# Where the merged score units stand among 38, and a masked maximum of four heads in two VectorE instructions

## The chip, the core and the metric

One core of a Trainium2 chip runs the whole program. The time is that of one execution on the device, in microseconds (us). Three runs of the kernel before took 2074.87 to 2077.82 us, with a median of 2076.77 us. TensorE (PE in the profile, PEld for its weight loads), VectorE (DVE), ScalarE (ACT), GpSimd (POOL) and the DMA queues (SP issues most transfers) run side by side, each in the order of its own list, and hand work to each other through semaphores.

## The reference

The input is 8 sequences of 1024 rows with 256 values. It passes a feed-forward block with 4-bit quantization, causal attention with 16 heads of 16 values, and the same feed-forward block again:

```
x = x + 0.5 * ffn(layernorm(x))
x = x + attention(layernorm(x))     # logits = q k^T / 4, masked above the diagonal,
                                    # attn = exp(logits - max) / sum, out = attn v
x = x + 0.5 * ffn(layernorm(x))
```

The change concerns the maximum over each row of masked logits, which must be known before the exponential.

## The kernel before, in words

Attention works on groups of four heads, 4 groups for each of 8 sequences, so 32 groups one after another. Each group runs through ten steps (`STEPS`, 0 to 9). In a step, TensorE computes scores with keys on the partitions for the four heads, into two pairs of PSUM banks (`hT_ps` and `av_ps`), ScalarE takes their exponentials, and TensorE multiplies those of the step before by the values (`values`, 8 matmuls of 512 columns, into the first bank of `gu_ps`). These scores have the row's maximum already taken off, because q and k carry it as extra rows.

That maximum comes from a second computation of the same scores, with queries on the partitions, cut into 38 units. A unit is `(h0, per, t, c, w)`: heads `h0` on, `per` of them, query tile `t` of 128 rows, key chunk `c`, and `w` columns for each head. A unit fills one PSUM bank. Where a tile's last chunk is short, several heads share the bank: two heads of 256 columns, or all four of 128 columns. There are 6 such units, called `several`: `per` is 4 for t = 0 and for t = 4's second chunk, and 2 for t = 1 and for t = 5's second chunk. The other 32 have one head, with 512 or 384 columns.

TensorE computes a unit (`max_unit`, L1319) and VectorE reduces it (`reduce_unit`). Where the unit touches the diagonal, `reduce_unit` issues for each head one custom instruction (L1334) that adds the mask and takes the maximum, followed by an instruction that reads the accumulator out. Otherwise it is one plain `tensor_reduce` (L1339). In this text u0 to u37 are the units by their place in `UNITS`, whatever they hold.

Units are dealt to the steps of other groups by their number alone. Steps 5 to 9 of a group carry u0 to u18 of the group two later, and steps 0 to 4 carry u19 to u37 of the group one later: u0 to u3 in step 5, u4 to u7 in step 6, u8 to u12 in step 7, u13 and u14 in step 8, u15 to u18 in step 9, u19 to u22 in step 0, u23 to u26 in step 1, u27 to u29 in step 2, u30 to u33 in step 3 and u34 to u37 in step 4. Within a step they stand between the score matmuls, and the last mostly behind `values`. They rotate through three banks: gu_ps's second and third and xd_ps. `bank_free` makes TensorE wait, before it writes a bank, until VectorE has read what stood there, so a unit waits for the one three entries before it. At the end of step 5 stands one more entry in the rotation: the transposition of the finished maxima (`turn_max`, L1663), whose bank is given back by `m_lo` (L1861), which VectorE runs behind u4. `finish_max` (L1855) is what VectorE does first in step 5: it reduces `part_max` to `row_max`. The first unit of each group waits for it, through `mx`, since it overwrites `part_max`.

The lines that set the order are these:

```
        several = [u for u in UNITS if u[1] > 1]
        single = [u for u in UNITS if u[1] == 1]
        SEVERAL_AT = (6, 13, 18, 23, 29, 35)
        UNITS = [(several if at in SEVERAL_AT else single).pop(0) for at in range(NU)]
```

The first 16 units of the first group are computed in the last two chunks of the q, k, v projection (`HEAD_PLAN`), and the rest of the first group's units and the first 19 of the second's at the start of attention, with nothing between them (`FIRST`).

Of the kernel before, what the change touches and what calls it, by code (L numbers as in the profile page):

```python
# [9 lines left out]
ALU = mybir.AluOpType  # L10
ACT = mybir.ActivationFunctionType
AX = mybir.AxisListType

P = 128
# [12 lines left out]
CHUNK = 512  # L27
# [11 lines left out]
GROUP = 4  # L39
# [28 lines left out]
def build(nc, x_in, wq_in, wk_in, wv_in, wo_in, wg_in, wu_in, wd_in, y_out):  # L68
    V, S, G, T = nc.vector, nc.scalar, nc.gpsimd, nc.tensor
    top = ExitStack()  # L70
    with top:
        def sem(name):
            return top.enter_context(nc.semaphore(name))

        def sb(ctx, name, shape, dt):
            return ctx.enter_context(nc.sbuf_tensor(name, shape, dt))
# [26 lines left out]
        mask_qk = sb(top, "mask_qk", [P, CHUNK], F32)  # L103
# [14 lines left out]
        part_max = sb(top, "part_max", [P, GROUP, SEQ_TILES, 2], F32)  # L118
# [453 lines left out]
        def feed_forward(phase, store, begin=None, end=None, parts=0):  # L572
# [5 lines left out]
            with ExitStack() as ctx:  # L578
# [72 lines left out]
                with nc.Block() as block:  # L651
# [360 lines left out]
        att_sem = {n: sem(f"att_{n}") for n in  # L1012
                   ("cleared smax masked reduced mx mT m_hi m_lo m_stored scoresA scoresB probsA probsB diag taken causal pv "
                    "o_sb o_sent sums o_packed inverse inverse_sent inverse_spread o_loaded ao filled").split()}
# [275 lines left out]

        UNITS = []
        for t in range(SEQ_TILES):
            for c in range(1 + t // 4):
                w = min(CHUNK, (t + 1) * P - c * CHUNK)
                per = CHUNK // w
                UNITS += [(h, per, t, c, w) for h in range(0, GROUP, per)]
        NU = len(UNITS)
        several = [u for u in UNITS if u[1] > 1]
        single = [u for u in UNITS if u[1] == 1]
        SEVERAL_AT = (6, 13, 18, 23, 29, 35)  # L1300
        UNITS = [(several if at in SEVERAL_AT else single).pop(0) for at in range(NU)]

        def once(eng, name, n, k):

            value = n + k
            if isinstance(value, int) and value <= 0:
                return
            eng.wait_ge(att_sem[name], value)
# [4 lines left out]
        def max_unit(pe, b, g, u, ps):  # L1313

            qs, ks, _ = ring[g % RING]
            h0, per, t, c, w = UNITS[u]
            out = ps[:, 0:per * w].rearrange("p (h w) -> p h w", h=per)
# [6 lines left out]
        def reduce_unit(dve, b, g, u, ps):  # L1324
            n = b * GROUPS + g
            h0, per, t, c, w = UNITS[u]
            if u == 0:
                once(dve, "mx", n, 0)
            once(dve, "smax", n * NU, u + 1)
            if c == t // 4:  # L1330

                dve.nop(nofuse=True)
                for e in range(per):
                    last = V.tensor_tensor_reduce(  # L1334
                        out=ps[:, e * w:(e + 1) * w], in0=ps[:, e * w:(e + 1) * w],
                        in1=mask_qk[:, CHUNK - w:CHUNK], scale=1.0, scalar=MASKED, op0=ALU.add, op1=ALU.max,
                        accum_out=part_max[:, h0 + e, t, c:c + 1])
            else:
                last = V.tensor_reduce(part_max[:, h0:h0 + per, t, c],  # L1339
                                       ps[:, 0:per * w].rearrange("p (h w) -> p h w", h=per),  # L1340
                                       AX.X, ALU.max)
            last.then_inc(att_sem["reduced"], 1)
# [21 lines left out]
        def head_reduced(dve, c, where):  # L1364

            for u in head_at.get((c, where), ()):
                reduce_unit(dve, 0, 0, u, head_bank(u))
# [66 lines left out]
        def attention():  # L1434
# [145 lines left out]
            with ExitStack() as ctx:  # L1580
# [24 lines left out]
                with nc.Block() as block:  # L1605
# [240 lines left out]
                    def _(dve):  # L1846
# [17 lines left out]
                        for e, (kind, g, *which) in enumerate(FIRST):  # L1864
                            if kind == "unit":
                                reduce_unit(dve, 0, g, *which, turn_ps[e % BANKS])
                            if (kind, g, *which) == ("unit", 0, NU - 1):
                                finish_max(0, 0)
                            if (kind, g, *which) == ("unit", 1, 3):
                                m_lo(0, 0, turn_ps[first_bank_of["turn_max", 0]])  # L1870

                        def group(b, g, last):
                            prev, nxt = before(b, g), later(b, g, 1, last)
                            for i in range(NS):
                                units = [(later(b, g, ahead, last), u, turn_ps[bank_of["unit", ahead, u]])
                                         for ahead, u in units_of[i] if later(b, g, ahead, last)]
                                if i == MAX_STEP and nxt:
                                    finish_max(*nxt)
                                for of, u, ps in units[:1]:
                                    reduce_unit(dve, *of, u, ps)  # L1880
                                if i == MAX_STEP + 1 and nxt:
                                    m_lo(*nxt, max_bank)
                                for of, u, ps in units[1:]:
                                    reduce_unit(dve, *of, u, ps)
                                if i == MAX_STEP + 2 and prev:
                                    one_over(dve, *prev)
# [37 lines left out]
```

## Time and profile before

| | |
|---|---|
| median of three runs | 2076.77 us |
| the profiled execution's own time | 2076.77 us |
| its span | 2074.9 us |
| PE busy | 2001.1 us (96%) |
| DVE busy | 1872.2 us (90%) |
| ACT busy | 1288.2 us (62%) |
| POOL busy | 1035.5 us (50%) |
| mean granted TensorE clock | 0.992 |

The busy times are means over stages with different limits. TensorE's is no measure of how full it is: matmuls overlap, and a matmul's row lasts longer than the time until the next one may start. Attention lies between about 650 and 1550 us of the span. In the lists of instructions, a number in square brackets at the end of a row is the idle time of that engine before the instruction, with what ended it.

### The profile page before, as it was taken

What the parts mean: (1) busy time and instruction counts of PE and PEld (TensorE: products, weight loads), DVE (VectorE), ACT (ScalarE), POOL (GpSimd) and SP (SyncE); (2) the same over time, 40 slices, a digit from 0 to 9 for tenths busy, and PEclk for the clock granted to TensorE, in tenths of its full rate; (3) what the DMA queues carried; (4) which work ended last, traced back from release to release, by engine and by line L of the source; (5) the groups of instructions that cost most, each with busy time, mean ns of one, the idle gap of its engine ahead of it and who ended that gap; (6) DMA issues with size and microseconds to landing.
All of it is one profiled execution on the core that took longest, in us unless ns stands there. A gap on an engine that the chain in (4) does not pass through costs nothing. (4 is left out here: it accounts for less than half of the span.)

```text
span 2074.9 us, 44137 instructions
## 1 busy us (share of the span) xinstructions
PE 2001.1 (96%) x13467; PEld 1316.7 (63%) x13467; DVE 1872.2 (90%) x4691; ACT 1288.2 (62%) x2171; POOL 1035.5 (50%) x1645
## 2 busy tenths in 40 slices
PE   4999999999998999999999999999998899999999
PEld 3888888888884333333333333333337788888888
DVE  7999999998988899999999999999946899999997
ACT  5454545544763677877777777777785345455553
POOL 5888888885655011111111111111111688888885
PEclk9999999999998899999999999999999999999999
DMA  6000000002685544444554445555326000000000
GB/s 217 10 0 0 0 0 0 0 1 83 231 259 160 119 130 133 137 136 137 146 141 128 137 136 135 132 146 146 112 75 215 6 16 20 20 20 20 15 21 26
DMA packets 134840, 185.02 MB, mean 89 GB/s; under 512 B 24928, under 2 KB 76512, under 8 KB 134368
## 3 DMA queue, kind: packets, MB, share of 16 engines
q1 hardware_dynamic: 132000, 182.11, 30.1%
q8 instruction: 75, 1.23, 0.2%
q10 hardware_dynamic: 2688, 1.05, 0.2%
q14 instruction: 77, 0.63, 0.1%
HBM read 113.90 MB, written 85.98 MB: 96 GB/s over the span
## 5 line engine op out<-in xcount | busy, mean ns | idle before, releaser
L1334 DVE CUSTOM_DVE_ANT_0 gu_ps<-gu_ps,mask_qk 128x512 f32<-128x512 f32 (+3 forms) x676 | 334.4, 530 | 52.4 <-PE gu_ps L1319 44.3
L1833 POOL TENSOR_SCALAR_AFFINE_SELECT diag_scores<-diag_scores 128x256 f32<-128x256 f32 (+1 forms) x192 | 94.6, 493 | 561.3 <-ACT diag_scores L1796 557.1
L1798 ACT ACTIVATE probs<-hT_ps 128x512 f32<-128x512 f32 (+3 forms) x320 | 273.6, 855 | 127.7 <-PE hT_ps L1678 70.8
L1319 PE MATMUL gu_ps<-k_stack,q_stack 96*128 96x512 bf16 (+3 forms) x1031 | 317.2, 340 | 9.8 <-DVE part_max L1334 3.7
L1697 PE MATMUL gu_ps<-probs,v_group 128*17 128x512 f32 (+3 forms) x3072 | 310.0, 491 | 2.5 <-ACT probs L1803 1.3
L928 PE MATMUL gu_ps<-wguT_hi,ffn_xT_hi 128*128 128x512 f32 (+1 forms) x768 | 310.1, 404 | 1.1 <-DVE ffn_xT_lo L697 1.1
L928 PE MATMUL gu_ps<-wguT_hi,ffn_xT_lo 128*128 128x512 f32 (+1 forms) x768 | 289.3, 377 | 0.0
L928 PE MATMUL gu_ps<-wguT_lo,ffn_xT_hi 128*128 128x512 f32 (+1 forms) x768 | 288.8, 376 | 0.0
L912 ACT ACTIVATE ffn_z<-xs,ffn_shift,ffn_rstd 128x256 f32 (+1 forms) x128 | 76.9, 601 | 323.1 <-POOL ffn_shift L779 323.0
L1798 ACT ACTIVATE probs<-av_ps 128x512 f32<-128x512 f32 (+3 forms) x320 | 275.3, 860 | 0.9 <-PE av_ps L1678 0.9
L1319 PEld LDWEIGHTS gu_ps<-k_stack,q_stack 96*128 96x128 bf16 x1031 | 94.0, 97 | 275.4 <-DVE part_max L1334 172.6
L1339 DVE TENSOR_REDUCE part_max<-gu_ps 128x1 f32<-128x512 f32 x355 | 231.9, 683 | 11.4 <-PE gu_ps L1319 11.3
L1673 PE MATMUL hT_ps<-q_stack,k_stack 98*128 98x512 bf16 (+3 forms) x768 | 229.4, 329 | 1.0 <-ACT probs L1798 0.9
L795 POOL TENSOR_TENSOR ffn_hq<-ffn_g_h,ffn_nscale 128x704 f32<-128x704 f32 (+1 forms) x256 | 210.5, 844 | 6.4 <-PE hT_ps L944 3.3
L935 PE MATMUL xd_ps<-wdT_hi,ffn_hT_hi 128*128 128x256 f32 x630 | 187.3, 297 | 9.0 <-DVE ffn_hT_lo L658 4.0
L1673 PE MATMUL av_ps<-q_stack,k_stack 98*128 98x512 bf16 (+3 forms) x768 | 194.0, 327 | 1.6 <-ACT probs L1798 1.3
L850 POOL TENSOR_TENSOR ffn_v_h<-ffn_h,ffn_rec 128x704 f32<-128x704 f32 x128 | 178.2, 1392 | 15.9 <-DVE ffn_rec L749 6.5
L935 PE MATMUL xd_ps<-wdT_hi,ffn_hT_lo 128*128 128x256 f32 x630 | 177.5, 282 | 0.0
L935 PE MATMUL xd_ps<-wdT_lo,ffn_hT_hi 128*128 128x256 f32 x630 | 177.4, 282 | 0.0
L1334 DVE CUSTOM_DVE_ANT_0 xd_ps<-xd_ps,mask_qk 128x128 f32<-128x128 f32 (+3 forms) x348 | 161.3, 494 | 5.8 <-PE xd_ps L1319 5.8
L928 PEld LDWEIGHTS gu_ps<-wguT_hi,ffn_xT_lo 128*128 128x128 f32 x768 | 144.4, 188 | 22.2
L928 PEld LDWEIGHTS gu_ps<-wguT_hi,ffn_xT_hi 128*128 128x128 f32 x768 | 144.9, 189 | 20.2 <-DVE ffn_xT_lo L697 1.8
(218 smaller groups left out, 4913.5 us busy)
## 6 DMA issues: line engine op xcount, KB each, us to landing
q_stack<-q_parts SPq DMA_DIRECT2D x192, 128.0 KB, 3.3
k_stack<-k_parts SPq DMA_DIRECT2D x192, 128.0 KB, 3.4
o_all<-o_sb SPq DMA_DIRECT2D x64, 256.0 KB
q_parts<-qkv_parts SPq DMA_DIRECT2D x32, 384.0 KB, 2.7
k_parts<-qkv_parts SPq DMA_DIRECT2D x32, 384.0 KB, 2.7
v_ones<-qkv_vst SPq DMA_DIRECT2D x16, 544.0 KB, 3.9
v_group<-v_ones SPq DMA_DIRECT2D x32, 272.0 KB, 4.3
xs<-in_L_attn_x SPq DMA_DIRECT2D x8, 1024.0 KB, 8.4
```

The lines of the kernel that those rows point to most:

```text
L795: last = G.tensor_tensor(blocks(hq[:, to:to + n]), blocks(g_h[:, of:of + n]), spread(nscale[:, par, of // BLK:(of + n) // BLK]), ALU.mult)
L850: G.tensor_tensor(blocks(v_h[:, par, :]), blocks(h[:]), spread(rec[:, OF_H]), ALU.mult).then_inc(s["v_h"], 1)
L912: S.activation(z[:, 1 - par, :], x_tile(i + 5), ACT.Identity, bias=shift[:], scale=rstd[:]).then_inc(s["z"], 1)
L928: last = T.matmul(gu_ps[:, n, 0:cols.stop - cols.start], x[:, buf, k * P:(k + 1) * P], w[:, k, cols], start=k == 0 and m == 0, stop=k == K ...
L935: T.matmul(to, x[:, k * P:(k + 1) * P], w[:, k, :], start=k == 0 and n == 0, stop=False)
L1319: mm = T.matmul(out[:, e, :], qs[0:STACK, h0 + e, t * P:(t + 1) * P], ks[0:STACK, h0 + e, c * CHUNK:c * CHUNK + w], start=True, stop=True)
L1334: last = V.tensor_tensor_reduce(out=ps[:, e * w:(e + 1) * w], in0=ps[:, e * w:(e + 1) * w], in1=mask_qk[:, CHUNK - w:CHUNK], scale=1.0, sc ...
L1339: last = V.tensor_reduce(part_max[:, h0:h0 + per, t, c], ps[:, 0:per * w].rearrange("p (h w) -> p h w", h=per), AX.X, ALU.max)
L1673: mm = T.matmul(scores[pair][:, e, at:at + w], ks[0:STACK_MAX, h, t * P:(t + 1) * P], qs[0:STACK_MAX, h, (j + 1) * CHUNK - w:(j + 1) * CHUNK],
L1697: mm = T.matmul(o_ps[h * VPAD:h * VPAD + VCOLS, CHUNK - w:CHUNK], vs[:, t, h, :], probs[:, h // 2, i % 2, h % 2, at:at + w], start=first, ...
L1798: S.activation(probs[:, pair, i % 2, :, first:w], scores[pair][:, :, first:w], ACT.Exp, scale=DH ** -0.5).then_inc(s[pr], 1)
L1833: G.affine_select(out=block_of, in_=block_of, compare_op=ALU.is_ge, fill=MASKED, base=0, pattern=[[0, 2], [0, count], [1, P]], channel_mul ...
```

## The change

Two edits. The four lines that spread the merged units over the list are gone, so that the units stand in the order in which the loops make them: u0 is the four-head unit of t = 0, u1 and u2 the two-head units of t = 1, u15 the four-head unit of t = 4, u20 and u21 the two-head units of t = 5. And a unit with all four heads is reduced otherwise: one `tensor_tensor` adds the mask to all 512 columns in PSUM, a semaphore is waited for, and one `tensor_reduce` takes the four maxima. Units with two heads or one keep the custom instruction.

```
@@ -1295,10 +1295,6 @@
                 UNITS += [(h, per, t, c, w) for h in range(0, GROUP, per)]
         NU = len(UNITS)
-        several = [u for u in UNITS if u[1] > 1]
-        single = [u for u in UNITS if u[1] == 1]
-        SEVERAL_AT = (6, 13, 18, 23, 29, 35)
-        UNITS = [(several if at in SEVERAL_AT else single).pop(0) for at in range(NU)]
@@ -1327,7 +1323,14 @@
             once(dve, "smax", n * NU, u + 1)
-            if c == t // 4:
+            if per == GROUP:
+
+                out = ps[:, :].rearrange("p (h w) -> p h w", h=per)
+                V.tensor_tensor(out, out, mask_qk[:, CHUNK - w:CHUNK].unsqueeze(1)
+                                .broadcast_to([P, per, w]), ALU.add).then_inc(att_sem["masked"], 1)
+                once(dve, "masked", n * 2, t // 4 + 1)
+                last = V.tensor_reduce(part_max[:, :, t, c], out, AX.X, ALU.max)
+            elif c == t // 4:
```

VectorE's list at the start of step 5, before. ISA is the custom instruction or its accumulator read; `row_max` is `finish_max`, `mT` is `m_lo`:

```order
L1855 TENSOR_REDUCE row_max<-part_max 128x32 [waits att_mT,att_reduced]
L1334 ISA gu_ps,part_max<-gu_ps,mask_qk 128x384 [waits att_mx,att_smax]
L1334 ISA part_max 128x1
L1334 ISA xd_ps,part_max<-xd_ps,mask_qk 128x384 [waits att_smax]
L1334 ISA part_max 128x1
L1334 ISA gu_ps,part_max<-gu_ps,mask_qk 128x384 [waits att_smax]
L1334 ISA part_max 128x1
L1334 ISA gu_ps,part_max<-gu_ps,mask_qk 128x384 [waits att_smax]
L1334 ISA part_max 128x1
L1334 ISA gu_ps,part_max<-gu_ps,mask_qk 128x512 [waits att_smax]
L1334 ISA part_max 128x1
L1861 TENSOR_TENSOR mT<-xd_ps,mT 32x128 [waits att_m_hi]
```

The same place in the changed kernel:

```order
L1858 TENSOR_REDUCE row_max<-part_max 128x32 [waits att_mT,att_reduced]
L1329 TENSOR_TENSOR gu_ps<-gu_ps,mask_qk 128x512 [waits att_smax,att_mx]
L1332 TENSOR_REDUCE part_max<-gu_ps 128x4 [waits att_masked]
L1337 ISA xd_ps,part_max<-xd_ps,mask_qk 128x256 [waits att_smax]
L1337 ISA part_max 128x1
L1337 ISA xd_ps,part_max<-xd_ps,mask_qk 128x256
L1337 ISA part_max 128x1
L1337 ISA gu_ps,part_max<-gu_ps,mask_qk 128x256 [waits att_smax]
L1337 ISA part_max 128x1
L1337 ISA gu_ps,part_max<-gu_ps,mask_qk 128x256
L1337 ISA part_max 128x1
L1337 ISA gu_ps,part_max<-gu_ps,mask_qk 128x384 [waits att_smax]
```

Behind `row_max` there stood four one-head units of 384 columns. Now there stand a four-head unit, two two-head units and one unit of 384 columns.

VectorE's list in step 9 and the start of step 0 (u15 to u20), before:

```order
L1339 TENSOR_REDUCE part_max<-xd_ps 128x1 [waits att_smax]
L1339 TENSOR_REDUCE part_max<-gu_ps 128x1 [waits att_smax] x2
L1334 ISA xd_ps,part_max<-xd_ps,mask_qk 128x256 [waits att_smax]
L1334 ISA part_max 128x1
L1334 ISA xd_ps,part_max<-xd_ps,mask_qk 128x256
L1334 ISA part_max 128x1
L1339 TENSOR_REDUCE part_max<-gu_ps 128x1 [waits att_smax] x2
```

And in the changed kernel:

```order
L1329 TENSOR_TENSOR xd_ps<-xd_ps,mask_qk 128x512 [waits att_smax]
L1332 TENSOR_REDUCE part_max<-xd_ps 128x4 [waits att_masked]
L1342 TENSOR_REDUCE part_max<-gu_ps 128x1 [waits att_smax] x2
L1342 TENSOR_REDUCE part_max<-xd_ps 128x1 [waits att_smax]
L1342 TENSOR_REDUCE part_max<-gu_ps 128x1 [waits att_smax]
L1337 ISA gu_ps,part_max<-gu_ps,mask_qk 128x256 [waits att_smax]
```

The first of these units, u15, was a plain reduction and is now the second four-head unit. The two-head unit that stood fourth is gone from here, and u20 is a two-head unit instead of a plain reduction.

## Rows read from the trace of the kernel before

**Rows 1.** Windows: us, then busy us (instructions) by engine, granted clock, DMA
```profile
900.00:1500.00 600.00, 595.50 (x4439) 228.78 (x4440) 548.28 (x1790) 470.20 (x756) 91.42 (x151) 1.00 0.49 136
```

**Rows 2.** Waits, 800 to 1700 us: waiting, releaser, total us, times, longest us
```profile
PEld gu_ps L1319 <- DVE part_max L1334: 139.2, 262, 0.9
```

**Rows 3.** VectorE in order of time, around 800 us: start, duration, instruction
```profile
780.30 0.22 DVE L1855 TENSOR_REDUCE row_max<-part_max 128x32 f32<-128x64 f32 x1
...
808.02 0.22 DVE L1855 TENSOR_REDUCE row_max<-part_max 128x32 f32<-128x64 f32 x1
```

**Rows 4.** TensorE in order of time, steps 5 and 6
```profile
1225.89 0.29 PE L1663 MATMUL xd_ps<-ident,row_max 128*32 128x128 f32 x1
...
1226.41 0.39 PE L1319 MATMUL gu_ps<-k_stack,q_stack 96*128 96x512 bf16 x1
...
1226.92 0.39 PE L1319 MATMUL gu_ps<-k_stack,q_stack 96*128 96x512 bf16 x1
...
1227.89 0.40 PE L1319 MATMUL xd_ps<-k_stack,q_stack 96*128 96x128 bf16 x4
1228.22 1.05 PE L1697 MATMUL gu_ps<-probs,v_group 128*17 128x512 f32 x8
```

**Rows 5.** TensorE's weight load of u6, same stretch
```profile
1227.89 0.23 PEld L1319 LDWEIGHTS xd_ps<-k_stack,q_stack 96*128 96x128 bf16 x4 [0.42 <-DVE mT L1861]
```

**Rows 6.** VectorE in order of time, steps 5 and 6
```profile
1224.30 0.22 DVE L1855 TENSOR_REDUCE row_max<-part_max 128x32 f32<-128x64 f32 x1
1224.70 0.57 DVE L1334 CUSTOM_DVE_ANT_0 gu_ps<-gu_ps,mask_qk 128x384 f32<-128x384 f32 x1 [0.17 <-DVE row_max L1855]
...
1225.69 0.14 DVE L1334 DVE_READ_ACCUMULATOR2_ANT part_max<- 128x1 f32 x1
...
1226.21 0.14 DVE L1334 DVE_READ_ACCUMULATOR2_ANT part_max<- 128x1 f32 x1
...
1226.73 0.14 DVE L1334 DVE_READ_ACCUMULATOR2_ANT part_max<- 128x1 f32 x1
1226.94 0.70 DVE L1334 CUSTOM_DVE_ANT_0 gu_ps<-gu_ps,mask_qk 128x512 f32<-128x512 f32 x1
...
1227.56 0.27 DVE L1861 TENSOR_TENSOR mT<-xd_ps,mT 32x128 bf16<-32x128 f32 x1
...
1228.65 0.33 DVE L1334 CUSTOM_DVE_ANT_0 xd_ps<-xd_ps,mask_qk 128x128 f32<-128x128 f32 x1
...
1228.90 0.33 DVE L1334 CUSTOM_DVE_ANT_0 xd_ps<-xd_ps,mask_qk 128x128 f32<-128x128 f32 x1
```

**Rows 7.** VectorE in order of time, weight preparation at the program's start
```profile
22.71 0.68 DVE L302 SCALAR_TENSOR_TENSOR qkv_z<-hT_ps,k_stack 128x512 f32<-128x512 f32 x1
23.42 0.69 DVE L305 SCALAR_TENSOR_TENSOR k_stack<-hT_ps,qkv_z 128x512 f32<-128x512 f32 x1
```

**Rows 8.** VectorE in order of time, steps 9 and 0
```profile
1235.35 0.69 DVE L1339 TENSOR_REDUCE part_max<-xd_ps 128x1 f32<-128x512 f32 x1
1235.95 1.28 DVE L1339 TENSOR_REDUCE part_max<-gu_ps 128x1 f32<-128x512 f32 x2
...
1237.78 0.47 DVE L1334 CUSTOM_DVE_ANT_0 xd_ps<-xd_ps,mask_qk 128x256 f32<-128x256 f32 x1
...
1238.16 1.28 DVE L1339 TENSOR_REDUCE part_max<-gu_ps 128x1 f32<-128x512 f32 x2
```

**Rows 9.** TensorE in order of time, start of step 0
```profile
1237.39 0.38 PE L1319 MATMUL gu_ps<-k_stack,q_stack 96*128 96x512 bf16 x1
...
1237.89 0.38 PE L1319 MATMUL gu_ps<-k_stack,q_stack 96*128 96x512 bf16 x1
```

**Rows 10.** VectorE's groups by shape: count, busy us, mean ns, idle before
```profile
L1334 DVE CUSTOM_DVE_ANT_0 gu_ps<-gu_ps,mask_qk 128x128 f32<-128x128 f32 x132 | 34.6, 323 | 0.8 <-PE xd_ps L1319 0.3 <-PE gu_ps L1319 0.3
...
L325 DVE TENSOR_TENSOR xs<-k_stack,w_neg_scale 128x512 f32<-128x512 f32 x3 | 2.9, 956 | 0.1
```

**Rows 11.** Windows, start of attention
```profile
660.00:670.00 10.00, 7.63 (x17) 1.51 (x16) 9.32 (x32) 0.25 (x1) 5.92 (x2) 0.50 0.44 94
```

## The prediction

> **What bounds the kernel now.** I read the windows first. Over 600 us in the middle of attention TensorE shows 99% busy and VectorE 91% [rows 1]. Neither number names the limit: matmuls overlap, and 9% of idle VectorE may be a pause TensorE sat through or one that cost nothing. So I went to the waits. The largest one on TensorE's side is a unit's weight load that waits for VectorE's masked reductions: 139.2 us in 262 cases [rows 2]. Part of that is only apparent, since a load that follows the value matmuls, 1.05 us long [rows 4], shows as idle while the array works. What is real has to be read in order of time.
>
> There a group lasts 27.7 us: the same row_max instruction starts at 780.30 and again at 808.02 us [rows 3], 27.72 by the printed digits. I take the stretch in [rows 4 to 6] for all groups. In steps 0 to 4 TensorE has nearly no gap, so it sets the pace there. In steps 5 and 6 it meets VectorE. There row_max starts at 1224.30 and cannot start sooner, since it needs u37, which TensorE computes only behind the values of step 4. The first unit then starts at 1224.70 [rows 6], and every entry of TensorE that follows runs right behind a release:
>
> - The transposition starts at 1225.89 [rows 4]. Its bank was released by u1, whose accumulator read ended at 1225.69 + 0.14 = 1225.83 [rows 6].
> - u4 starts at 1226.41. u2 ended at 1226.21 + 0.14 = 1226.35.
> - u5 starts at 1226.92. u3 ended at 1226.73 + 0.14 = 1226.87.
> - u6 starts at 1227.89. m_lo ended at 1227.56 + 0.27 = 1227.83. The load was idle for 0.42 us [rows 5].
>
> So the release takes about 0.05 us, and there is no slack from row_max to u6. Whatever is added to VectorE's work on u0 to u3 delays TensorE by the same amount.
>
> **The prices on VectorE**, as the distance from one start to the next:
>
> - A 384-column unit: 1226.21 − 1225.69 = 0.52 (two neighbouring reads in [rows 6]).
> - A plain reduction of 512 columns: 0.60 (1235.35 to 1235.95 in [rows 8]), finished after 0.69.
> - A two-head unit: two custom instructions at 0.38 each (1237.78 to 1238.16 in [rows 8]), so 0.77, with its accumulator read ended 0.14 later, 0.91 after its start.
> - A four-head unit before: four at 0.25 (1228.65 to 1228.90 in [rows 6]), so 1.00.
> - A four-head unit after does not occur in the trace. The nearest pair is two instructions of 512 columns on PSUM operands, the second waiting by semaphore for the first: 22.71 to 23.42 is 0.71, of which 0.68 is the first itself [rows 7]. I take 0.69 + 0.03 for the masking, then 0.60 until the next start: 1.32, and 0.72 + 0.69 = 1.41 until it is finished. Work is added: 0.32 us for each of two units in a group.
>
> Bounds for this price. Below: if the two overlapped as independent ones do, 0.60 + 0.60 = 1.20. Above: a wait of 0.17 as behind row_max [rows 6] and a masking of 0.956 us, the slowest tensor_tensor of that size (L325 in [rows 10]), give 1.32 + 0.14 + 0.27 = 1.73. I take 1.32 because the pair of [rows 7] has the same width, the same PSUM source and the same kind of wait.
>
> A rule that speaks for the change must be weighed here. By their durations, the eight instructions of a four-head unit sum to 4 × (0.323 + 0.14) = 1.85 us [rows 6, 10], against 1.38 for the new two. But the trace starts the next one 0.25 us after the last, although 0.33 + 0.14 = 0.47 were due, so they overlap and the sum of busy times is not their price. The Trainium skill, VectorE: DVE Perf Modes, section Rules for kernel authors, says to keep down the number of chained VectorE operations rather than the number of semaphores, since each drains the pipe anyway. By that rule a four-head unit would get 0.47 us cheaper. The trace does not agree for these instructions; the result it would give is the second rival.
>
> **Steps 5 and 6 after the change.** I keep 1224.70 as the start of u0.
>
> - u0 (four heads): next start at 1226.02.
> - u1 (two heads): next start at 1226.79, finished at 1226.93. The transposition can start at 1226.98, 1.09 later than now.
> - u2 (two heads): next start at 1227.56, finished at 1227.70. u4 can start at 1227.75, 1.34 later.
> - u3 (384 columns): finished at 1228.22. u5 starts at 1228.27, 1.35 later.
> - u4 is now 384 columns wide. VectorE can begin it 0.5 us after TensorE did (1226.41 to 1226.94 now, [rows 4, 6], less 0.05 for its width), at 1228.22. m_lo follows 0.52 later and ends at 1229.0, against 1227.83: 1.17 later.
> - u6 starts at 1229.05, 1.16 later. It is a single 384-column matmul instead of four of 128 columns, 0.06 us less before the values. These start at 1229.32 against 1228.22 [rows 4], 1.10 later, and u7 behind them moves by as much.
>
> VectorE has by then caught up. u5 is read from 1229.0 and u6 from 1229.5, done by 1230.1, while u7 reaches TensorE only at 1228.22 + 1.0 + 1.1 = 1230.3. So no backlog passes on, and step 7 starts shifted by 1.10 us and otherwise as before. Two of its reductions become masked ones, which costs little (a masked 512 reaches its accumulator read after 0.62, [rows 6]).
>
> **Steps 9 and 0.** u15 starts at 1235.35 [rows 8] and becomes the second four-head unit. u16 then starts at 1236.67 instead of 1235.95 and is finished at 1237.36, u17 at 1237.96. u19, which waits for u16 and starts at 1237.39 now [rows 9], moves by 0.02. u20 waits for u17 and moves from 1237.89 to 1238.01, by 0.12. u18 is now plain, 0.17 us cheaper than the two heads that stood there, and the units behind find their banks free. Cost: 0.12 us.
>
> **Steps 1 to 4** lose four-head and two-head units. VectorE gets lighter there by 1.00 + 2 × 0.77 − 3 × 0.60 = 0.7 us, and that is worth nothing, because TensorE sets the pace and the last unit, u37, still comes behind the values. TensorE's columns stay the same over a group; they only move.
>
> **Sum.** Steps 5 to 9 carry units for the group two later, so 30 of the 32 groups have them: 30 × (1.10 + 0.12) = 36.6 us. At the start of attention VectorE is the limit with nothing beside it (93% busy, [rows 11]). The units from u16 of the first group to u18 of the second are of the same kinds as before, so only the two dearer four-head units count, 2 × 0.32 = 0.6. The projection's end gets one four-head and one two-head unit in place of two plain ones, 1.32 + 0.77 − 1.20 = 0.9, and 0.3 for the dearer other one; about half of that lies in VectorE's pauses: 0.6. Together 37.8 us. The profiled execution took 2076.77 us around a span of 2074.9, and that is also the median of the three, so 2076.8 + 37.8 = 2114.6, about 2115 us.
>
> With the lower price (and u0 starting 0.14 us sooner, since the pause behind row_max might be the custom instruction's own) step 5 costs 1.10 − 0.12 − 0.14 = 0.84 and step 9 nothing: 25 us, 2102. With the upper price, 0.41 more in both places: 30 × 2.04 + 1 = 62 us, 2139.
>
> **Rivals.**
>
> 1. No change (2077). VectorE's 9% of idle time takes the added work. For it: its total grows by 0.64 us in a group, and 51.7 of 600 us idle [rows 1] is 2.4 us in each 27.7. Against it: the idle time lies in steps 0 to 4 and 8, and the added work in step 5, with no slack from row_max to u6 [rows 4 to 6]. It would need releases that come about 1 us before TensorE asks for them.
> 2. Faster. The place is step 6, where the load of u6 is idle for 0.42 us until m_lo ends [rows 5]. If the two-instruction form were as cheap as the busy sums say, VectorE could be ahead there and this wait would fall away: 30 × 0.42 = 12.6 us, about 2064 us. It decides only if u0 to u2 take no more on VectorE than the 3 × 0.52 = 1.56 us they take now. Against it: the two two-head units alone are 1.54, so even a free u0 would do no better than now.
> 3. Much slower. TensorE's granted clock was 0.50, its 1.2 GHz level, at the start of attention, when it waited for VectorE unit after unit [rows 11]. It is 1.00 in the steady part [rows 1]. If the longer waits in steps 5 and 6 brought the clock down for about 3 us of TensorE's work in each group, 3 us more would be spent there: 30 × (1.22 + 3) = 127 us, about 2204 us. Against it: TensorE would still work three quarters of step 5.
>
> **Chances.** Forecast 0.87, no change 0.05, faster 0.04, clock 0.04. What can be told from no change in this kernel is about 0.2%, 4 us. Everything between 2081 and 2139 belongs to the forecast. The range for 8 in 10 is 2098 to 2130: it leaves out most of the upper bound's last 9 us, which need two unlikely prices at once, and goes 4 us under the lower sum for slack that the rounding of 0.05 us steps hides. Slower by over 0.2%: 0.90 (forecast and clock, less 0.01 for a forecast that came out tiny). Within 0.2%: 0.06. Faster: 0.04.
>
> **What the changed profile would show.** A group's period of 28.9 to 29.0 us. A tensor_tensor of 128x512 with about 0.69 us, followed by its reduction 0.03 us after its end. The transposition 1.1 us later behind row_max than its present 1.59 us. Weight loads of u4 and u5 that wait for the custom reductions (L1337). VectorE's start-to-start of a plain reduction still 0.60. If the period is the same, my reading of the slack in step 5 is wrong. If the transposition comes 0.6 us later instead of 1.1, the two-head units were cheaper behind each other than I take them. If the loss is in step 0 or 1, the backlog after u15 did pass on.

## The result and the profile after

The changed kernel took 2110.34 us (median of 4 runs, 2107.82 to 2112.45) against 2077.30 us for the kernel before in the same comparisons. The ratio is 1.016, with a 95% interval of 1.0144 to 1.0176. It is 33 us slower. The prediction was 2115 us in a range of 2098 to 2130, slower with a chance of 0.90.

The profiled execution took 2113.86 us, 3.5 us above the median, and its span is 2112.1 us, 37.2 us longer than the one before. The page shows what changed in the totals, and how little they say:

```profile
PE 2017.9 (96%) x13467; PEld 1317.1 (62%) x13467; DVE 1892.3 (90%) x4307; ACT 1283.9 (61%) x2171; POOL 1037.6 (49%) x1645
```

VectorE has 384 instructions fewer (4307 against 4691), and its busy time rose by 20 us. Its share is 90% as before. In the same 600 us as in [rows 1]:

```profile
900.00:1500.00 600.00, 581.05 (x4258) 217.32 (x4258) 540.64 (x1478) 451.06 (x729) 89.02 (x147) 1.00 0.49 132
```

TensorE is down from 595.5 to 581.1 us and VectorE from 548.3 to 540.6: fewer groups fit into the same time, and both engines stand idle for more of it. The granted clock is 1.00, so the third rival did not happen.

The period is read from row_max, as in [rows 3]. VectorE in order of time, changed kernel (start, duration, instruction; 816.00 to 844.80 is one period, 700.69 and 1566.06 are the second and the last of 32):

```profile
700.69 0.22 DVE L1858 TENSOR_REDUCE row_max<-part_max 128x32 f32<-128x64 f32 x1
...
816.00 0.22 DVE L1858 TENSOR_REDUCE row_max<-part_max 128x32 f32<-128x64 f32 x1
...
844.80 0.22 DVE L1858 TENSOR_REDUCE row_max<-part_max 128x32 f32<-128x64 f32 x1
...
1566.06 0.22 DVE L1858 TENSOR_REDUCE row_max<-part_max 128x32 f32<-128x64 f32 x1
```

The kernel before, for the same two ends:

```profile
697.14 0.22 DVE L1855 TENSOR_REDUCE row_max<-part_max 128x32 f32<-128x64 f32 x1
...
1529.75 0.22 DVE L1855 TENSOR_REDUCE row_max<-part_max 128x32 f32<-128x64 f32 x1
```

A group now takes 28.79 us and took 27.72 (the distance that nearly all neighbours have, here and wherever a period is given below; a few are some tenths longer, and one of the changed kernel's is 1.4 us longer). Over the 30 periods from the second row_max to the last, that is 865.4 − 832.6 = 32.8 us, which is all of the median's 33. The rest of the span's difference is 4.3 us that lie ahead of the first unit's reduction, where nothing was changed (between 40 and 100 us the granted clock was 0.91 in this execution and 1.00 in the one of the kernel before), −0.8 us from there to the second row_max, and +0.9 us behind the last.

Here is step 5 after the change. VectorE in order of time:

```profile
844.80 0.22 DVE L1858 TENSOR_REDUCE row_max<-part_max 128x32 f32<-128x64 f32 x1
845.05 0.70 DVE L1329 TENSOR_TENSOR gu_ps<-gu_ps,mask_qk 128x512 f32<-128x512 f32 x1
845.78 0.69 DVE L1332 TENSOR_REDUCE part_max<-gu_ps 128x4 f32<-128x512 f32 x1
846.39 0.42 DVE L1337 CUSTOM_DVE_ANT_0 xd_ps<-xd_ps,mask_qk 128x256 f32<-128x256 f32 x1
...
847.11 0.14 DVE L1337 DVE_READ_ACCUMULATOR2_ANT part_max<- 128x1 f32 x1
...
847.88 0.14 DVE L1337 DVE_READ_ACCUMULATOR2_ANT part_max<- 128x1 f32 x1
...
849.04 0.28 DVE L1864 TENSOR_TENSOR mT<-xd_ps,mT 32x128 bf16<-32x128 f32 x1
```

TensorE in the same stretch:

```profile
846.53 0.34 PE L1315 MATMUL gu_ps<-k_stack,q_stack 96*128 96x384 bf16 x1 [0.15 <-DVE part_max L1332]
847.31 0.28 PE L1666 MATMUL xd_ps<-ident,row_max 128*32 128x128 f32 x1 [0.44 <-DVE part_max L1337]
...
848.07 0.34 PE L1315 MATMUL gu_ps<-k_stack,q_stack 96*128 96x384 bf16 x1 [0.26 <-DVE part_max L1337]
...
848.59 0.34 PE L1315 MATMUL gu_ps<-k_stack,q_stack 96*128 96x384 bf16 x1
...
849.37 0.34 PE L1315 MATMUL xd_ps<-k_stack,q_stack 96*128 96x384 bf16 x1
849.64 1.05 PE L1700 MATMUL gu_ps<-probs,v_group 128*17 128x512 f32 x8
```

The first of these rows is u3. The rest is the same chain of releases as in [rows 4, 6], stretched. u1 is finished at 847.11 + 0.14 = 847.25 and the transposition starts at 847.31; u2 is finished at 848.02 and u4 starts at 848.07; m_lo ends at 849.32 and u6 starts at 849.37. Each still comes 0.05 to 0.06 us behind its release. Measured from row_max:

| from row_max | before | after | later by | predicted |
|---|---|---|---|---|
| start of u0's reduction | 0.40 | 0.25 | −0.15 | 0 |
| transposition | 1.59 | 2.51 | 0.92 | 1.09 |
| u4 | 2.11 | 3.27 | 1.16 | 1.34 |
| u5 | 2.62 | 3.79 | 1.17 | 1.35 |
| u6 | 3.59 | 4.57 | 0.98 | 1.16 |
| values of step 5 | 3.92 | 4.84 | 0.92 | 1.10 |

Every entry behind the first is 0.17 or 0.18 us short of the forecast, 0.15 of it from the first line. The rest is u1, which passed VectorE on to u2 after 0.72 us (846.39 to 847.11) instead of 0.77, less the 0.02 us that u0 took over its price. In steps 9 and 0 the second four-head unit costs a little. TensorE, changed kernel, u15 and then u19 and u20:

```profile
856.34 0.39 PE L1315 MATMUL xd_ps<-k_stack,q_stack 96*128 96x128 bf16 x4
...
858.85 0.39 PE L1315 MATMUL gu_ps<-k_stack,q_stack 96*128 96x512 bf16 x1
...
859.45 0.39 PE L1315 MATMUL gu_ps<-k_stack,q_stack 96*128 96x256 bf16 x2
```

Three rows of the kernel before are needed here and below (u37's matmul, its reduction, and u15's matmul):

```profile
1222.97 0.39 PE L1319 MATMUL gu_ps<-k_stack,q_stack 96*128 96x512 bf16 x1
...
1223.51 0.70 DVE L1334 CUSTOM_DVE_ANT_0 gu_ps<-gu_ps,mask_qk 128x512 f32<-128x512 f32 x1
...
1234.93 0.38 PE L1319 MATMUL xd_ps<-k_stack,q_stack 96*128 96x512 bf16 x1
```

u20 starts 3.11 us behind u15. Before it was 1237.89 − 1234.93 = 2.96 (u20 in [rows 9], u15 in the last of these rows). So 0.15 us go there, and 0.92 + 0.15 = 1.07 is the whole growth of the period.

### The profile page after: what moved, and what is told of

Same layout as the page of the kernel before. It is cut to its first block and busy times, and to the rows that moved or that the text cites. A ratio compares the mean times of both kernels' runs of the same rounds, so it can differ in the third digit from the quotient of the medians.

```text
span 2112.1 us, 43720 instructions
## 1 busy us (share of the span) xinstructions
PE 2017.9 (96%) x13467; PEld 1317.1 (62%) x13467; DVE 1892.3 (90%) x4307; ACT 1283.9 (61%) x2171; POOL 1037.6 (49%) x1645
## 5 line engine op out<-in xcount | busy, mean ns | idle before, releaser
L1337 DVE CUSTOM_DVE_ANT_0 gu_ps<-gu_ps,mask_qk 128x512 f32<-128x512 f32 (+2 forms) x515 | 293.5, 596 | 72.7 <-PE gu_ps L1315 71.8
L1315 PEld LDWEIGHTS gu_ps<-k_stack,q_stack 96*128 96x128 bf16 x1000 | 91.4, 97 | 289.3 <-DVE part_max L1337 157.1
L1573 POOL TENSOR_TENSOR o_group<-o_group,o_inverse 128x512 f32<-128x512 f32 x32 | 41.5, 1296 | 237.8 <-DMA o_inverse<-inverse_all 237.8
```

The lines of the kernel that those rows point to most:

```text
L1315: mm = T.matmul(out[:, e, :], qs[0:STACK, h0 + e, t * P:(t + 1) * P], ks[0:STACK, h0 + e, c * CHUNK:c * CHUNK + w], start=True, stop=True)
L1337: last = V.tensor_tensor_reduce(out=ps[:, e * w:(e + 1) * w], in0=ps[:, e * w:(e + 1) * w], in1=mask_qk[:, CHUNK - w:CHUNK], scale=1.0, sc ...
```

## The experiments

The theory: VectorE's work is on the path in step 5 alone (from row_max to u6), hidden elsewhere, so the changed order makes most of the loss, and the new instruction form costs only where it stands in step 5 or where VectorE has no pause behind it. The main rival: VectorE at 90% is the limit all round, and the time follows its total.

**The two edits apart.** `order_only` drops the reordering lines and keeps the custom instructions:

```
-        several = [u for u in UNITS if u[1] > 1]
-        single = [u for u in UNITS if u[1] == 1]
-        SEVERAL_AT = (6, 13, 18, 23, 29, 35)
-        UNITS = [(several if at in SEVERAL_AT else single).pop(0) for at in range(NU)]
```

> The changed order with the old custom instructions for the four-head units. Theory (no slack from row_max to u6, slack elsewhere): u0 takes 1.0 us where 0.52 stood, u1 and u2 take 0.77 where 0.52 stood, so the transposition moves by 0.7 us, u4 and u5 by about 1.0 and the values of step 5 by 0.74; nothing in steps 9 and 0. Period 28.45 us, 30 x 0.74 = 22 us over the kernel before, about 2099 us. Rival (VectorE is the limit all round, only its total counts): the order leaves the total as it is, so 2077 us.

Measured: 2097.34 us, ratio 1.0096 (1.0077 to 1.0115), period 28.45 us. Its row_max of the profile is at 809.31; TensorE then shows

```profile
811.63 0.29 PE L1659 MATMUL xd_ps<-ident,row_max 128*32 128x128 f32 x1 [0.42 <-DVE part_max L1330]
```

which is 2.32 us behind it against 1.59 before: 0.73 later, where 0.7 was expected.

`form_only` keeps the spread-out order and has the masking and reduction in two instructions (the second part of the change alone).

> The old spread-out order with the new two-instruction form for the four-head units. Theory: u6 and u23 stand where VectorE waits for TensorE right after them (0.34 us behind u6, 0.44 us behind u24), so the 0.32 us more of each are hidden but for about 0.05: 0 to 2 us slower, 2077 to 2079 us, period 27.7 to 27.8. Rival (VectorE's total counts): 64 x 0.32 = 20 us slower, 2098 us. Rival (the new form is cheaper, by the sum of busy times): 0.47 x 62 = up to 29 us faster.

Measured: 2077.36 us, ratio 1.0001 (0.9991 to 1.0011), period 27.72 us, as before. VectorE in steps 5 and 6 of this kernel, row_max, u6 and u7:

```profile
809.92 0.22 DVE L1862 TENSOR_REDUCE row_max<-part_max 128x32 f32<-128x64 f32 x1
...
813.99 0.72 DVE L1333 TENSOR_TENSOR xd_ps<-xd_ps,mask_qk 128x512 f32<-128x512 f32 x1
814.75 0.69 DVE L1336 TENSOR_REDUCE part_max<-xd_ps 128x4 f32<-128x512 f32 x1
815.36 0.70 DVE L1341 CUSTOM_DVE_ANT_0 gu_ps<-gu_ps,mask_qk 128x512 f32<-128x512 f32 x1
```

and u7 in the kernel before:

```profile
1229.74 0.70 DVE L1334 CUSTOM_DVE_ANT_0 gu_ps<-gu_ps,mask_qk 128x512 f32<-128x512 f32 x1 [0.20 <-PE gu_ps L1319]
```

The form takes 815.36 − 813.99 = 1.37 us here and is dearer than four custom instructions (1.00). But before, VectorE stood idle for 0.20 us in front of u7, waiting for its matmul, and started it 1229.74 − 1224.30 = 5.44 us behind row_max. Here the idle time is gone, and u7 starts 815.36 − 809.92 = 5.44 us behind row_max again. Both rivals fall: the total does not count, and the form is not cheaper.

The two halves are +20 us (order) and 0 (form), together +33. They do not add up, because the form's price depends on its place: in `order_only` u0 costs 1.0 us in step 5, in the changed kernel 1.34 (845.05 to 846.39), less the 0.15 us by which it starts sooner there, and u15 adds the 0.15 us of step 0. The periods, 28.45 and 28.79 us, are 0.34 apart, which is 10 of the 13 us. Where the other 3 lie is not shown.

**One reduction more, in two places.** `extra_busy` is the kernel before with a piece of work on VectorE whose result nobody uses. `extra_idle` is the same with `u == 27`. The lines that issue it (the tile `spare_max` is declared elsewhere):

```
             once(dve, "smax", n * NU, u + 1)
+            if u == 1:
+                V.tensor_reduce(spare_max[:, 0:1], mask_qk[:, :], AX.X, ALU.max)
```

> The kernel before with one more plain reduction of 512 columns (0.60 us, from the mask in SBUF into a spare tile, result unused) in front of u1, in step 5. Theory: no slack there, so the transposition, u4, u5 and u6 all move by 0.6 us: period 28.3 us, 31 x 0.6 = 18 to 19 us slower, 2095 us. Rival (VectorE's 9% idle time absorbs it): 2077 us.

Measured: 2094.51 us, ratio 1.0081 (1.0058 to 1.0103), period 28.28 us. The added instruction takes 0.60 us until the next start:

```profile
811.93 0.68 DVE L1332 TENSOR_REDUCE spare_max<-mask_qk 128x1 f32<-128x512 f32 x1
812.53 0.56 DVE L1337 CUSTOM_DVE_ANT_0 xd_ps<-xd_ps,mask_qk 128x384 f32<-128x384 f32 x1
```

and the period grew by 0.56. The other 0.04 went into no pause: u1 behind it reaches its accumulator read after 0.47 us (812.53 to 813.00) and took 0.51 before (1225.18 to 1225.69).

> The same extra reduction in front of u27, between steps 1 and 2, where VectorE waits 0.69 us for TensorE two units later. Theory: hidden, 2077 to 2079 us, period 27.7 us. Rival (VectorE's total counts wherever the work stands): as much slower as with the extra reduction in step 5, 18 us, 2095 us.

Measured: 2077.44 us, ratio 1.0000 (0.9988 to 1.0013), period 27.72 us. VectorE's busy share in the middle of attention rose from 91.4% to 93.4% (560.48 us in 600) and the time did not move:

```profile
900.00:1500.00 600.00, 595.46 (x4439) 228.44 (x4439) 560.48 (x1815) 470.84 (x757) 92.00 (x152) 1.00 0.50 136
```

The same instruction costs 17 us in one place and nothing in the other.

**Step 5 against steps 9 and 0.** `front_restored` is the changed kernel with u0, u1 and u2 back at their old places:

```
+        several = [u for u in UNITS if u[1] > 1]
+        single = [u for u in UNITS if u[1] == 1]
+        PLACE = dict(zip((6, 13, 18, 15, 20, 21), several))
+        UNITS = [PLACE[at] if at in PLACE else single.pop(0) for at in range(NU)]
```

> The changed kernel, with only the first three merged units put back to their old places (u6, u13, u18). The four-head unit of t = 4 stays at u15 and the two-head units of t = 5 at u20 and u21, and the four-head units keep the new form. Theory (step 5 makes the loss, steps 9 and 0 the small rest): the 0.92 us of step 5 are gone, 0.15 to 0.2 us in step 0 stay: period 27.9 us, about 2082 us. Rival (each merged unit that is crowded costs alike): half of the loss stays, period 28.3 us, 2094 us.

Measured: 2082.15 us, ratio 1.0021 (1.0013 to 1.0030), period 27.87 us. Three units moved out of the front give back 28 of the 33 us. In a period of this kernel the values of step 5 start 3.92 us behind row_max, as before the change. The 0.15 us that stay are those seen in step 0.

**The pause behind row_max.** The first line of the table was the main miss: u0's new masking starts 0.25 us behind row_max, the custom instruction 0.40. In the code each unit's custom instructions have one no-op in front of them, and the new masking has none.

`after_nop` puts one there:

```
+                dve.nop(nofuse=True)
                 V.tensor_tensor(out, out, mask_qk[:, CHUNK - w:CHUNK].unsqueeze(1)
```

> The changed kernel with the no-op that stands in front of every custom reduction put in front of the new masking too. In the changed profile the masking starts 0.25 us after row_max, in the kernel before the custom instruction started 0.40 us after it. Theory (the no-op makes that pause, and it explains why step 5 cost 0.92 us and not the 1.10 predicted): the masking starts 0.15 us later, nothing hides it, 30 x 0.15 = 4.5 us slower than the changed kernel, about 2115 us. Rival (the pause belongs to the custom instruction itself): 2110 us as the changed kernel.

Measured: 2119.77 us, ratio 1.0197 to the kernel before (1.0183 to 1.0211), so 0.37% or 8 us more than the changed kernel by the ratios. The masking now starts 0.35 us behind row_max:

```profile
817.86 0.22 DVE L1859 TENSOR_REDUCE row_max<-part_max 128x32 f32<-128x64 f32 x1
818.21 0.70 DVE L1330 TENSOR_TENSOR gu_ps<-gu_ps,mask_qk 128x512 f32<-128x512 f32 x1
```

and the period is 28.96 us, 0.17 more, which is 5 us over 30 groups. The masking behind row_max moved by 0.10 us and not by the expected 0.15, so the no-op makes two thirds of that pause's difference, and what makes the other 0.05 is not shown. The other 0.07 us of the period come from u15, whose masking has the no-op in front of it too. TensorE in this kernel, u15 and u20:

```profile
829.51 0.39 PE L1315 MATMUL xd_ps<-k_stack,q_stack 96*128 96x128 bf16 x4
...
832.68 0.39 PE L1315 MATMUL gu_ps<-k_stack,q_stack 96*128 96x256 bf16 x2
```

That is 3.17 us against 3.11 in the changed kernel. Where the 3 us between 5 and 8 lie is not known.

`before_no_nop` takes it away from the custom reductions of the kernel before:

```
-                dve.nop(nofuse=True)
                 for e in range(per):
                     last = V.tensor_tensor_reduce(
```

> The kernel before without the no-op in front of the custom reductions. Theory: u0 starts 0.25 instead of 0.40 us behind row_max, and TensorE gets all of it, since every entry up to u6 waits for its release: 30 x 0.15 = 4.5 us faster, about 2072 us, period 27.57. Rival (the pause belongs to the custom instruction): 2077 us.

Measured: 2061.84 us, ratio 0.9919 (0.9906 to 0.9933), period 27.25 us. It is faster, by three times what was expected. VectorE in order of time (u37, row_max, u0, u4) shows where:

```profile
805.20 0.70 DVE L1333 CUSTOM_DVE_ANT_0 gu_ps<-gu_ps,mask_qk 128x512 f32<-128x512 f32 x1
...
805.99 0.22 DVE L1854 TENSOR_REDUCE row_max<-part_max 128x32 f32<-128x64 f32 x1
806.25 0.57 DVE L1333 CUSTOM_DVE_ANT_0 gu_ps<-gu_ps,mask_qk 128x384 f32<-128x384 f32 x1
...
808.38 0.70 DVE L1333 CUSTOM_DVE_ANT_0 gu_ps<-gu_ps,mask_qk 128x512 f32<-128x512 f32 x1
```

together with TensorE's start of u37 and of u4:

```profile
804.77 0.39 PE L1319 MATMUL gu_ps<-k_stack,q_stack 96*128 96x512 bf16 x1
...
807.96 0.39 PE L1319 MATMUL gu_ps<-k_stack,q_stack 96*128 96x512 bf16 x1
```

u0 starts 0.26 us behind row_max instead of 0.40. But u37 is also read 805.20 − 804.77 = 0.43 us after its matmul started, against 1223.51 − 1222.97 = 0.54 before, and u4 0.42 against 0.53 ([rows 4, 6]). So the no-op costs 0.11 us where a custom instruction waits for TensorE. A third such place is u7. TensorE in the kernel before, u7 and u10:

```profile
1229.21 0.39 PE L1319 MATMUL gu_ps<-k_stack,q_stack 96*128 96x512 bf16 x1
...
1230.56 0.39 PE L1319 MATMUL gu_ps<-k_stack,q_stack 96*128 96x512 bf16 x1
```

VectorE starts u7 at 1229.74, 0.53 us behind its matmul (0.43 without the no-op), finishes it at 1230.36 + 0.14 = 1230.50, and u10, which takes its bank, starts 0.06 us later. So u37, u4 and u7 are all on the path: 0.14 + 3 × 0.11 = 0.47, and the period fell by 0.47. That is 14 of the 17 us. My expectation had counted u0 alone.

`after_no_nop` tests that account on the changed kernel, where u0 has no no-op to lose.

> The changed kernel without the no-op in front of the custom reductions. Without it, the kernel before had a period of 27.25 instead of 27.72 us: a custom instruction that waits starts 0.11 us sooner, at u37, u4 and u7, and u0 0.14 us sooner. In the changed kernel u0 has no no-op already. Theory: 3 x 0.11 = 0.33 us come off, period 28.46 us, 30 x 0.33 = 10 us faster than the changed kernel, 2100 us. Rival (TensorE or ScalarE takes over in between): less than half of it, 2105 us or more.

Measured: 2100.03 us, ratio 1.0108 (1.0093 to 1.0123), period 28.46 us: 0.33 us off each period, as worked out.

`two_max` gives part_max a half for even and one for odd groups, so that u0 need not wait until row_max is finished:

```
-        part_max = sb(top, "part_max", [P, GROUP, SEQ_TILES, 2], F32)
+        part_max = sb(top, "part_max", [P, 2, GROUP, SEQ_TILES, 2], F32)
...
-                once(dve, "mx", n, 0)
+                once(dve, "mx", n - 1, 0)
```

and every use of part_max takes the half `n % 2`.

> The kernel before with part_max doubled, one half for even and one for odd groups, so that u0 need not wait for row_max to be finished. Theory: u0 starts about 0.2 us behind row_max instead of 0.40, and this 0.2 us comes off step 5: 30 x 0.2 = 6 us faster, 2071 us. Rival (other things, such as the values or ScalarE, hold step 5 as well): 2077 us.

Measured: 2069.53 us, ratio 0.9959 (0.9945 to 0.9972), period 27.48 us. u0 starts 0.15 us behind row_max, 0.25 sooner than before, and the period fell by 0.24:

```profile
807.77 0.22 DVE L1855 TENSOR_REDUCE row_max<-part_max 128x32 f32<-128x64 f32 x1
807.92 0.57 DVE L1334 CUSTOM_DVE_ANT_0 gu_ps<-gu_ps,mask_qk 128x384 f32<-128x384 f32 x1
```

This is the theory from the other side: time taken from this chain comes back one to one, too. TensorE's transposition and u4 show which entries carry it:

```profile
809.28 0.27 PE L1663 MATMUL xd_ps<-ident,row_max 128*32 128x128 f32 x1
...
809.63 0.39 PE L1319 MATMUL gu_ps<-k_stack,q_stack 96*128 96x512 bf16 x1
```

The transposition comes 1.51 us behind row_max, only 0.08 sooner than before (1.59), and u4 comes 1.86 us behind it, the full 0.25 sooner (2.11). So the path runs from u0, u1 and u2 to u4, and from there over m_lo to u6. The transposition hangs beside it.

`two_max_no_nop` has both edits, the doubled part_max and no no-op.

> Both of the last two edits. Theory: u0 starts about 0.13 us behind row_max, 0.27 us sooner: 30 x 0.27 = 8 us faster, about 2069 us. Rival (only one of the two pauses exists at a time): as the better of the two alone, 2071 us.

Measured: 2060.05 us, ratio 0.9916 (0.9902 to 0.9929), period 27.23 us. That is the lowest median of the study, 0.84% below the kernel before and not to be told from `before_no_nop` (2061.84). The expected 2069 us missed: it had again counted u0 alone, and it had the two edits add up. u0 does start 0.14 us behind row_max (803.91 to 804.05), 0.12 sooner than in `before_no_nop`, but this brings only 0.02 us per group. The time is that of the better edit alone, as the rival had it, though not for the rival's reason. TensorE of this kernel, with the last score matmuls in front of u4:

```profile
805.37 0.34 PE L1319 MATMUL gu_ps<-k_stack,q_stack 96*128 96x384 bf16 x1
805.54 0.27 PE L1662 MATMUL xd_ps<-ident,row_max 128*32 128x128 f32 x1
805.65 0.38 PE L1672 MATMUL hT_ps<-q_stack,k_stack 98*128 98x128 bf16 x2
805.87 0.38 PE L1319 MATMUL gu_ps<-k_stack,q_stack 96*128 96x512 bf16 x1
```

u3, the transposition, the scores and u4 follow each other without an idle mark, and u4 starts 0.17 us behind the end of u2's reduction (805.56 + 0.14 = 805.70) instead of 0.05 or 0.06. From u3 to u4 TensorE sets the pace now, and a VectorE that is sooner there releases nothing sooner.

## Why the prediction came out as it did

- **No slack from row_max to u6.** Right for u0, u1 and u2. After the change each entry still starts 0.05 to 0.06 us behind its release, and `extra_busy` (0.56 of 0.60 us arrive) and `two_max` (0.24 of 0.25 come back) show it in both directions. For u3, which the prediction counted in, no run shows it: it is finished at 1226.87, 0.07 us before VectorE starts u4, whose start depends on u4's own matmul. And the stretch is not the only one in which VectorE is on the path: by `before_no_nop` u37's reduction and u7's are on it too. The change left both as they were, so this cost the forecast nothing.
- **The price of the new form, 1.32 us.** Right within 0.02: 1.34 from start to start (845.05 to 846.39), the reduction starting 0.03 us after the masking's end. Four custom instructions were 1.0. The 0.956 us in the upper bound was a mean of three, of which one took 1.12 us, so that bound was drawn too low; nothing came near it. By their busy sums the old form would have been dearer; `form_only` gained nothing. The Trainium skill (VectorE: DVE Perf Modes, Rules for kernel authors) advises to keep the number of operations down. These runs do not agree: eight instructions that overlap took 1.0 us, and two of which the second waits for the first took 1.34.
- **Step 5: 1.10 us.** Measured 0.92. The term that was mis-sized is the start of u0: the 0.40 us behind row_max was kept as it stood, although I had named the pause as possibly the custom instruction's own. The masking, which has no no-op in front of it, starts 0.25 us behind row_max. `after_nop` shows that 0.10 of these 0.15 us are the no-op's; the custom instruction lost 0.14 with it in `before_no_nop`. The two-head unit u1, 0.72 us instead of 0.77, is the other small part.
- **Steps 9 and 0: 0.12 us.** Measured 0.15, and `front_restored` leaves just that. In `order_only`, with custom instructions in u15, the period holds no such part (28.45 us, 0.73 more, all of it in step 5).
- **Steps 1 to 4: nothing.** Right. They got lighter on VectorE by 0.7 us, an estimate from the prices, and gained nothing: steps 5 and 0 account for the whole growth of the period. `extra_idle` shows that work put in front of u27 costs nothing either.
- **Start of attention and the projection: 1.2 us.** Missed, in a small term. The change lost nothing there: the two profiles differ by −0.8 us from the first reduction to the second row_max. The first period, in which the clock is partly still at its lower level (0.67 granted on average before, 0.70 after), came out anywhere from 28.5 to 31.6 us in the profiles of this study, so one profile of each does not decide this term.
- **Sum.** 30 × 1.07 = 32 us instead of 36.6 + 1.2, for a measured 33. With the measured start of u0 the same working gives 30 × (0.95 + 0.12) = 32. The path through steps 5 and 0 was the right one. The forecast came out 5 us high, for the most part by the start of u0 (30 × 0.15 = 4.5 us).

## What to carry to other kernels

Where two engines are both over 90% busy in a loop, neither share tells what an added instruction costs. Read one period in order of time, mark where each engine starts right behind a release of the other, and price an edit by that stretch only: here 0.6 us of work cost 17 us in one place of the list and nothing in another. Put the units that take longest to read where the reader is about to wait anyway, and never right behind a step that everything else depends on (here the finished maximum). Compare two forms of the same work from start to start, and not by busy sums.

## What the runs showed of the hardware that I had not expected

A no-op on VectorE's list in front of an instruction that waits for a semaphore is not free. In front of the custom instructions it cost 0.11 us where the engine had to wait for TensorE (0.54 to 0.43 us from the matmul's start to the reduction's), and 0.14 us behind row_max. In front of the new masking it cost 0.10 us behind row_max, and 0.06 us at u15, where the engine waits for TensorE (0.43 to 0.49 us). Taking it away from the custom reductions made the kernel before 0.8% faster (2061.84 us). Where VectorE was behind with its work, the distances did not change: a 384-column unit's read came 0.52 us after that of the unit before it with the no-op between them ([rows 6]) and without (806.73 to 807.25 us in `before_no_nop`).
